# Unread matmuls on TensorE ahead of the projections and the decay broadcasts of a fused delta-rule and MoE block

**Profile.** The page is one execution under the profiler, slowest core; times in us unless marked ns, Lnnn a source line. Parts: engine busy times, 40 slices in busy tenths (PEclk is TensorE's granted clock), DMA queues, the critical chain, the costliest instruction groups (busy, mean ns, idle before and its releaser), DMA issues.

```text
span 7946.7 us, 128119 instructions
## 1 busy us (share of the span) xinstructions
PE 6133.5 (77%) x41472; PEld 4339.3 (55%) x41472; DVE 4732.0 (60%) x11688; ACT 3013.4 (38%) x5573; POOL 2662.6 (34%) x2989
## 2 busy tenths in 40 slices
PE   5787877877877778778787777787777877878777
PEld 3555554555545655546555456554565545655555
DVE  5655566655566555665556765556655566555662
ACT  2333334433344433343333443334333334333343
POOL 3333223433233332333322343323433233332331
PEclk6677666776667776667776677666777667766667
DMA  1000000000000000000000000000000000000000
GB/s 61 2 2 3 3 2 2 3 3 3 2 2 3 3 3 3 2 2 2 3 3 2 2 3 3 3 2 2 3 3 3 3 2 2 2 3 3 2 2 3
DMA packets 26490, 30.22 MB, mean 4 GB/s; under 512 B 4072, under 2 KB 22768, under 8 KB 25328
## 3 DMA queue, kind: packets, MB, share of 16 engines
q1 hardware_dynamic: 25712, 20.49, 0.8%
HBM read 16.29 MB, written 4.19 MB: 3 GB/s over the span
## 4 chain that ended last, share of the span: by engine, by line
PE 43%; issue 29%; POOL 15%; DVE 9%; ACT 3%; POOLq 1%; SPq 0%; DVEq 0%; ACTq 0%; DMA 0%
PE bank L852 42%; POOL NP L589 4%; POOL Gam L617 4%; POOL Gam L614 3%; POOL NP L586 2%; DVE NP L1245 2%; DVE NP L1378 2%; DVE hn L1231 1%; POOL NP L592 1%; PE bank L856 1%; POOL frstd L655 1%; ACT Gam L743 1%; ACT NP L689 1%; DVE Gam L1397 1%; DVE lpp L1265 0%
## 5 line engine op out<-in xcount | busy, mean ns | idle before, releaser
L852 PE MATMUL bank<-QK 64*128 64x256 f32 (+1 forms) x4096 | 1378.4, 466 | 260.0 <-ACT pT L815 108.5
L852 PEld LDWEIGHTS bank<-QK 64*128 64x128 f32 (+1 forms) x4096 | 611.4, 183 | 863.3 <-ACT pT L815 262.8
L1245 DVE SCALAR_TENSOR_TENSOR NP<-bank,conv_w,NP 128x255 f32<-128x255 f32 (+2 forms) x2304 | 929.6, 471 | 78.1 <-ACT NP L689 78.1
L839 ACT ACTIVATE QK<-bank,b 128x256 f32<-128x256 f32 x1024 | 422.7, 470 | 1176.5 <-PE bank L852 1175.0
L852 PE MATMUL bank<-mT,W 128*128 128x256 f32 x2048 | 671.0, 489 | 0.1
L852 PE MATMUL bank<-xnT,Wqkv 128*128 128x256 f32 x1536 | 583.3, 527 | 108.5 <-DVE NP L1245 53.5
L1563 DVE SCALAR_TENSOR_TENSOR moe<-bank,wsel,moe 128x128 f32<-128x128 f32 x512 | 156.1, 347 | 847.4 <-PE bank L852 847.4
L852 PE MATMUL bank<-NP,head_cols 128*32 128x256 f32 x1536 | 206.8, 484 | 498.3 <-POOL NP L586 498.2
L852 PE MATMUL bank<-W,QK 128*128 128x128 f32 x4096 | 538.0, 287 | 22.5 <-DVE moe L1563 22.5
L743 ACT COPY Gam<-NP 32x256 f32<-32x256 f32 x512 | 321.1, 627 | 612.3 <-DVE fac L1385 607.8
L852 PEld LDWEIGHTS bank<-W,QK 128*128 128x128 f32 x4096 | 525.9, 203 | 47.8 <-DVE moe L1563 28.6
(11 more groups left out here) (211 smaller groups left out, 11626.7 us busy)
## 6 DMA issues: line engine op xcount, KB each, us to landing
xin<-in_x SPq DMA_DIRECT2D x33, 128.0 KB, 2.1
out<-moe SPq DMA_DIRECT2D x32, 128.0 KB, 1.8
W<-in_W SPq DMA_DIRECT2D x1, 2048.0 KB
NP<-in_c_q_sel SPq DMA_DIRECT2D x1, 1536.0 KB, 8.7
NP<-in_c_k_sel SPq DMA_DIRECT2D x1, 1536.0 KB, 11.9
NP<-in_c_alpha_sel SPq DMA_DIRECT2D x1, 1024.0 KB, 5.4
Wqkv<-in_Wq SPq DMA_DIRECT2D x1, 512.0 KB, 12.7
Wqkv<-in_Wk SPq DMA_DIRECT2D x1, 512.0 KB, 13.2
```

The lines of the kernel that those rows point to most:

```text
L839: ins = s.activation(h1[:, n % 2, f, :], ps[:, q, :], ACT.Gelu_apprx_tanh, bias=b1[:, n, f:f + 1])
L852: return mm(out_, lhsT, rhs, start=first, stop=last)
L1245: v.scalar_tensor_tensor(acc[:, n % 2, m, j:T], ps[:, m, 0:T - j], conv_w[:, kind, c, PAD - j:KT - j], acc[:, n % 2, m, j:T], ALU.mult, AL ...
```

**Timings so far.**

| what | value |
|---|---|
| median time | 7937.8 us (7932.78 to 7957.76, 3 runs) |
| span of the profiled execution | 7946.7 us |
| TensorE matmul busy | 6133.5 us (77%), 41472 instructions |
| VectorE busy | 4732.0 us (60%) |
| ScalarE busy | 3013.4 us (38%) |
| GpSimd busy | 2662.6 us (34%) |
| mean granted TensorE clock | 0.703 of full speed |
| chain that ended last | PE 43%, issue 29%, POOL 15%, DVE 9%, ACT 3% |

**Task.**

```python
def _forward(x, ...):            # first layer, H = 16 heads of 64
    q = _causal_dwconv(x @ Wq, qcw, qcb)   # the same for k and v
    q, k = _rope(q), _rope(k)              # then each scaled to norm 1
    beta = sigmoid(x @ bw + bb)
    alpha = exp(-exp(A_log) * softplus(x @ gkw + gkb + dt_bias))
    o = _delta_rule(q, k, v, alpha, beta, D_param)
    o = (x @ Wg) * silu(rms_norm(o) * onorm_w)
    return o @ Wo

def step(S, inp):                # inside _delta_rule, over the 256 tokens
    ot = q_t @ S + D * sum(q_t * k_t) * v_t
    S_new = a_t * (S - b_t * k_t (k_t @ S)) + b_t * k_t v_t
# second layer: layer norm, 16-head attention, layer norm,
# router with the best 2 of 8 experts, experts of 128 -> 512 -> 128
x = x + _forward(_layernorm(x)); x = x + _L0_ffn_ref(_layernorm(x))
```

**Change tried.** A new function of TensorE's program issues n products of a bf16 identity (128x128) with 512 columns of a constant selector table into a bank that is about to be filled. Three of them stand before each of the 12 projection steps, after the wait for the bank, and one before each of the 16 decay broadcasts. The products that follow overwrite the bank, so nothing reads what they wrote; they signal nothing. That is 36 + 16 = 52 more matmuls for each sequence.

```diff
+            def keep_active(ps, n):
+
+                for _ in range(n):
+                    product(ps[:], identb[:], q_sel[:, 0, 0:4, :].rearrange("p c k -> p (c k)"))
...
                         if reused(i, use):
                             pe.wait_ge(*free_at(i, use))
+                        keep_active(bank(use), 3)
                         ps = pair(bank(use))
                         for m, (kind, c) in enumerate(which):
                             ins = product(ps[:, m, :], Wqkv[:, kind, c * P:(c + 1) * P], xnT[:])
...
                     ps = bank(("alpha", h))
+                    keep_active(ps, 1)
                     pe.wait_ge(v_alpha.sem, v_alpha.at(i, 7))
 
                     product(ps[:, 0:NT * GW], alpha_sel[:, h * P:(h + 1) * P],
```

**Outcome.** Change in run time: -2.7%.

The changed kernel takes 7737.47 us (7713.46 to 7742.73, 4 runs) against 7937.85 us before: ratio 0.9731, 95% interval 0.9712 to 0.9751. The medians differ by 200 us, or 2.5%; the ratio puts it at 2.7%. Among the runs of the experiments further down, one of the kernel before (8016.55 us) is over 1.5% above its fastest and is left out of the ratios.

A forecast was written before the change was run, and what follows sets the result against it. What binds changes within a sequence; in the heads it is TensorE, half of them at 1.2 GHz. 9.5 - 3.5 - 1 = 5 us a sequence, about 150 us over 31 sequences, gives 7790 us, range 7640 to 8110 us.

The forecast's parts named there:

- TensorE is on the path in the heads and half of them run at 1.2 GHz: Heads: TensorE binds; the last 8 of 16 heads run at 1.2 GHz, k and q products 2.07 us against 1.13.
- One full-height product in each head holds the clock: Heads: one added full-height bf16 product per head may keep the clock up, so 8 heads gain 0.94 us each.
- this outcome: Heads: the extra product does not hold the clock; 6 to 8 us a sequence lost, about 8160 us; slower 0.32.
- The clock fell where only the 64-row float32 products were left: Heads: clock stayed up with full-height bf16 selector products between heads, fell to 0.50 with only 64-row float32 products left.
- The added matmuls cost 16 x 0.22 = 3.5 us in the heads, and the clock gives back 7.5 us: Heads: 16 added matmuls of 0.22 us on the path; 8 heads gain 0.94 us each if the clock holds.
- The transposes and selector products behind the heads gain about 2 us: Behind the heads: these ran at 1.2 GHz and would gain about 2 us a sequence if the clock stays up.
- The 36 matmuls in front of the projections cost 1 us: Projection stage: about 8 us of TensorE, mostly hidden in waits for GpSimd and VectorE; about 1 us a sequence not hidden.

**Why the prediction came out nearly right, and where its sum was off.**

The main cause of the measured outcome is the clock in the heads. One extra full-height bf16 matmul of 512 columns in each head keeps TensorE at 2.4 GHz: the k and q products cost 604.8 us in place of 856.1, and the stage of the 16 heads 28.43 us a sequence in place of 35.43. That is 7.0 us of the 7.4 us that a sequence gained. With that matmul alone, and none in front of the projections, the kernel took 7751.3 us against 7932.7 beside it; with the projections' matmuls alone, 8034.9 us.

The forecast was 7790 us, from 5 us gained in each of 31 sequences; measured were 7737.5 us and 7.1 us a sequence. The mechanism was right. That the sum came so near is in part luck: the heads gave 3.0 us more than it had, and the 2 us that it had for the products behind them did not come. Point by point:

- *TensorE is on the path in the heads and half of them run at 1.2 GHz.* Right: 8.9 of 16 heads were slow before (k and q products of 1.7 us or more), where the one sequence that was read had shown 8. (In its fast stretch TensorE was busy for 7.44 us of 8, where the prediction says 7.12 or more.)
- *One full-height product in each head holds the clock.* Right, and this was the step most in doubt. 0.45 of 16 heads were slow after it. Cut to 32 rows, it held nothing: 10.4 of 16 were slow and the kernel took 8236.4 us, where the prediction had put this outcome at 8160 us. Cut to 128 columns, it held the clock in part of the heads (4.3 of 16 slow, 7866.9 us).
- *The clock fell where only the 64-row float32 products were left.* Not so. Each head already had a full-height bf16 product, the broadcast of its decays with 258 columns, and the clock was down all the same (0.40 us for a broadcast and 2.07 us for the products behind it). So it is not enough that such a product is there. With 258 full-height bf16 columns in a head 8.9 of 16 heads were slow, with 128 more 4.3, and with 512 more 0.45.
- *The added matmuls cost 16 x 0.22 = 3.5 us in the heads, and the clock gives back 7.5 us.* The gain is about right, the cost is the term that was mis-sized. Before, a slow head took 2.33 us and a fast one 1.45 us from start to start (heads with nothing between them), so that 8.9 slow heads had 8.9 x 0.88 = 7.8 us to give back. With the added matmul a head takes 1.54 us on average: it paid 0.09 us and not 0.22, or 1.4 us for all 16, because part of it fell into time in which TensorE had been waiting for VectorE (0.28 us before the k and q products of two heads). That makes 6.4 us, against the forecast 4.0. The selector products and products of the second layer that lie among the heads took 1.0 us less, which the sum did not have, and the few heads that stayed slow take about 0.4 us off again: 7.0 us.
- *The transposes and selector products behind the heads gain about 2 us.* Wrong as a gain of time. The transposes did fall from 1.97 to 1.09 us, but the stage from them to the first join product went from 48.83 to 49.05 us. In it the chain that ended last runs, in one sequence, for 21 us on end over GpSimd, which works through the 32-row inverse step by step (L614 and L617), and TensorE is busy for only 31.3 of 46 us.
- *The 36 matmuls in front of the projections cost 1 us.* Too high: the stage took 0.30 us more, and with these 36 taken out again it still took 0.21 us more, as the added matmul of the first head also falls into it. TensorE waited for GpSimd before the sums of squares for 498.3 us before and 383.4 us after, and the projections' own products took 96 us less, so the matmuls lie in waits and partly repay themselves in clock. They are not shown to help: without them the kernel measured the same within its interval.
- *Not in the sum at all:* the clock in the joins and outputs. With the same instructions that stage takes 88 to 90 us in most sequences and over 94 us in some, with a mean granted clock of 0.77 in one of 88.8 us and 0.71 in one of 95.6 us. 7 of 31 sequences were that long before and 1 after, but then 9 more took 91.5 to 93.3 us (1 before), so that the change is worth 0.58 us a sequence. With the matmul in the heads alone it was 0.1 us. In the kernel with the projections' matmuls alone 15 of 31 were long, and that is the 55 us by which its profiled span was longer. Each count is from one execution, and why the clock falls more or less often there was not isolated.

The first sequence shows what the added matmuls cost where they do not help. Its heads begin at the low clock and have no selector products among them; the extra matmul did not raise the clock, a head took 2.75 us from start to start, and the sequence lost 9 us, 6.4 of them in the heads.

At the high clock one extra matmul begins 0.216 to 0.226 us behind the other (4078.08 to 4078.73 us for three), and at the low one 0.40 us behind the first and 0.427 us behind the second (4058.14, 4058.54, 4058.97 us, and the next product at 4059.39). The Trainium skill's page "TensorE: Matmul & The Clock Gate", section "Back-to-back issue gap", has two formulas for isolated matmuls that come, as estimates for 512 columns, to 216 ns and 427 ns; these traces agree at both clocks. The same section has about 131 ns for each matmul of 512 columns in a sustained stream; here three on end stayed at 216 ns, and the measurement decides.

**What to carry to other kernels.**

Where TensorE is the bound and its granted clock is at half, look at what its products are, not only at whether it is busy: a run of half-height float32 products, with a full-height bf16 product of 258 columns between them, stayed at 1.2 GHz at 100% busy. Here one more full-height bf16 matmul of 512 columns in each group held 2.4 GHz. It took 0.22 us of TensorE and made a group that was fast anyway 0.09 us longer. It paid where TensorE set the time and the clock was up, or was brought up by other products, near the start of the stretch. Where TensorE waited for other engines the faster clock gave no time back. A matmul of the same length with 32 rows was a pure loss (43.16 us for the heads of a sequence against 35.43, and 8236.4 us against 7932.7 in all), and one with 128 columns gained less (31.54 us for the heads, 0.8% in all, where 512 columns gained 2.7%).

The mean granted clock does not say what was gained. It was 0.769 with all the added matmuls and 0.738 with those in the heads alone, at times that cannot be told apart, and with those in front of the projections alone it was 0.728, above the 0.703 of the kernel before, and the kernel was 1.2% slower.

**What the runs showed of the hardware.**

- Busy time does not tell the clock. In the heads of the first sequence TensorE was busy for 8.00 of 8 us in slice after slice, and the granted clock was 0.50 in all of them. The Trainium skill's page "TensorE: Matmul & The Clock Gate", section "What's actually happening", says that "the default state is throttled, and activity releases the throttle", and ties the clock to how busy the engine has been. The traces agree that the clock comes up behind activity: in the 10 sequences of the changed kernel whose first head began low, it was up by the third. They do not agree that busy time is the measure: a 32-row matmul kept TensorE at least as busy as the 128-row one (8.00 against 7.87 and 7.81 of 8 us in slices of the heads) and left 10.4 of 16 heads slow, against 0.45.
- Holding the clock and raising it are different. The same matmul in each head held 1.00 in all of the other 31 sequences once the clock had come up, and raised nothing in 16 heads (44 us) of the first one.
- The clock can make one stage take two lengths with the same instructions: the joins and outputs took 88 to 90 us or about 95, and between one kernel and another the number of long ones went from 7 to 15, 10 or 1 of 31. One profiled execution of each does not show whether the change or chance moved it. A difference of a us or two a sequence in this kernel can come from that alone, and the stage table shows it.
